# Linear attention with an MLP: k features laid by tokens through DMA block moves and VectorE 32x32 turns instead of TensorE, k features ahead of q, and a last MLP split in token halves

**Profile.** The page is one execution under the profiler, slowest core; times in us unless marked ns, Lnnn a source line. Parts: engine busy times, 40 slices in busy tenths (PEclk is TensorE's granted clock), DMA queues, the critical chain, the costliest instruction groups (busy, mean ns, idle before and its releaser), DMA issues.

```text
span 1380.6 us, 35735 instructions
## 1 busy us (share of the span) xinstructions
PE 1342.5 (97%) x14088; PEld 874.5 (63%) x14088; DVE 999.6 (72%) x2242; ACT 588.5 (43%) x1013; POOL 280.0 (20%) x526
## 2 busy tenths in 40 slices
PE   4899999999999999999999999999999999999987
PEld 2756757566575766757566575766747566575754
DVE  5887776777767687776777767687776777767663
ACT  2756262452615436262352615436262352615421
POOL 3030040501305031040501305031040501305010
PEclk8799999999999999999999999999999999999999
DMA  5101020010202002020020202002020020100000
GB/s 137 32 2 32 3 47 2 9 40 2 47 2 45 4 2 47 2 47 2 3 46 2 47 2 45 4 2 47 2 47 2 2 47 2 32 2 16 2 16 16
DMA packets 86843, 30.66 MB, mean 22 GB/s; under 512 B 68008, under 2 KB 86312, under 8 KB 86696
## 3 DMA queue, kind: packets, MB, share of 16 engines
q1 hardware_dynamic: 86696, 28.33, 9.2%
HBM read 19.93 MB, written 8.39 MB: 21 GB/s over the span
## 4 chain that ended last, share of the span: by engine, by line
PE 96%; DVE 2%; ACT 1%; issue 0%; DMA 0%; SPq 0%; ACTq 0%; DVEq 0%
PE fring L1033 33%; PE ring L991 12%; PE ring L1081 9%; PE fring L1045 8%; PE o_ps L1110 5%; PE ring L1062 5%; PE ring L1138 5%; PE fring L1017 4%; PE s_ps L1128 4%; PE ring L1091 3%; PE o_ps L1115 3%; PE o_ps L1017 2%; PE s_ps L1017 2%; PE fring L1001 1%; DMA wqkv_sb<-in_Wqkv 0%
## 5 line engine op out<-in xcount | busy, mean ns | idle before, releaser
L1033 PE MATMUL fring<-h,w 128*128 128x512 f16 x2048 | 462.6, 380 | 0.0
L1033 PEld LDWEIGHTS fring<-h,w 128*128 128x128 f16 x2048 | 194.1, 98 | 230.3
L745 DVE TENSOR_TENSOR probs<-ring,causal 128x512 f32<-128x512 f32 x256 | 159.3, 684 | 90.3 <-PE ring L1081 90.2
L401 POOL TENSOR_TENSOR rn_t<-rn 128x64 f32<-128x64 f32 x93 | 27.2, 292 | 959.1 <-DVE ssq L707 954.2
L458 ACT ACTIVATE h<-fring 128x512 f16<-128x512 f32 x192 | 113.9, 593 | 234.6 <-PE fring L1033 214.0
L991 PE MATMUL ring<-wqkv_sb,xT 128*128 128x512 f32 (+1 forms) x512 | 175.2, 493 | 5.7 <-DMA wqkv_sb<-in_Wqkv 2.4
L670 DVE SCALAR_TENSOR_TENSOR h<-fring,h 128x512 f16<-128x512 f32 x192 | 130.3, 685 | 63.9 <-ACT h L458 63.0
L879 DVE TENSOR_SCALAR feat<-ring,cst 128x512 f32<-128x512 f32 x128 | 97.8, 806 | 66.7 <-PE ring L1062 66.7
L991 PEld LDWEIGHTS ring<-wqkv_sb,xT 128*128 128x128 f32 x512 | 94.4, 192 | 77.6 <-issue 69.3
L1081 PE MATMUL ring<-feat 64*128 64x128 f32 x2048 | 135.0, 281 | 1.5 <-ACT feat L535 1.1
L1081 PEld LDWEIGHTS ring<-feat 64*128 64x128 f32 x2048 | 121.8, 190 | 11.2 <-issue 8.7
(11 more groups left out here) (131 smaller groups left out, 1736.3 us busy)
## 6 DMA issues: line engine op xcount, KB each, us to landing
x_land<-in_x SPq DMA_DIRECT2D x16, 512.0 KB, 4.3
out<-y SPq DMA_DIRECT2D x16, 512.0 KB, 3.3
x_blocks<-in_x SPq DMA_DIRECT2D x120, 64.0 KB, 3.6
h<-in_k SPq DMA_DIRECT2D x1, 1024.0 KB, 6.7
wqkv_sb<-in_Wqkv SPq DMA_DIRECT2D x1, 768.0 KB, 5.0
h<-in_k SPq DMA_DIRECT2D x1, 512.0 KB, 6.9
bqkv_sb<-in_bqkv SPq DMA_DIRECT2D x1, 384.0 KB, 5.5
om<-in_omega SPq DMA_DIRECT2D x16, 16.0 KB, 3.1
```

Of the source, the lines that this page charges most:

```text
L745: tt(probs[:, 2 * half + odd, :, :], ring[n % RING][:, :].rearrange("p (h t) -> p h t", h=4), causal[:, :].unsqueeze(1).to_broadcast([P, 4 ...
L1033: ins = mm(fring[n % F_RING][:, :], w1[:, k, m * P:(m + 1) * P], h0[:, k, part, :], start=(k + part == 0), stop=(k == HT - 1 and part == 1))
```

**Timings so far.**

- time, median of 3 (us): 1383.24 (1380.83 to 1385.39)
- profiled execution: time, span (us): 1382.29, 1380.6
- TensorE matmul busy: 1342.5 us (97%), 14088 instructions
- VectorE busy: 999.6 us (72%)
- ScalarE busy: 588.5 us (43%)
- GpSimd busy: 280.0 us (20%)
- chain that ended last, by engine: PE 96%; DVE 2%; ACT 1%; issue 0%; DMA 0%
- mean granted TensorE clock: 0.985
- DMA queue of the kernel's transfers: 28.33 MB, 9.2% of 16 engines

**Task.**

```python
qkv = x @ Wqkv + bqkv                       # x: (16, 512, 256) float32
q, k, v = per-head views of qkv             # 16 heads of 16
def _features(x, omega, quad_nodes, quad_weights):
    xn = x / jnp.maximum(jnp.linalg.norm(x, axis=-1, keepdims=True), 1e-12)
    proj = jnp.einsum('bhtd,rhdm->rbhtm', xn, omega)        # R = 2, M = 32: 64 features a head
    arg = jnp.clip(proj * sqrt_2s - s, -20.0, 20.0)
    feat = jnp.exp(arg) / np.sqrt(M) * sqrt(quad_weights)
qf, kf = _features(q), _features(k)
# causal linear attention, chunks of 128 tokens:
kv_cur = cumsum(k_ch * v_ch) + kv_state
k_cur = cumsum(k_ch) + k_state
out_ch = (q_ch . kv_cur) / maximum(q_ch . k_cur, 1e-6)
x = layernorm(x + out @ Wout + bout)
# MLP 256 -> 1024 -> 1024 -> 256, kernels of +1/-1 from booleans, scalars s0, s1, s2:
h = concat([x, -x]); h = relu(s0 * (h @ K0)) * 2; h = relu(s1 * (h @ K1)) * 2; h = s2 * (h @ K2)
x = layernorm(x + h)
```

**Change tried.** The k features are no longer turned by TensorE. SyncE issues 32 SBUF-to-SBUF DMAs a sequence that move 32x128 blocks of k features to other partitions (`move_k`), and VectorE turns 32x32 squares out of them into `kf` (`turn_k`, six of 128x512 a sequence); the copies by ScalarE are gone. So that a block holds tokens of all four tiles, the features are kept in an order of tokens in which neighbours are those of different tiles: the first pass of ScalarE and VectorE writes every fourth element, and `scores` and `causal_sum` read every fourth element. Group order is k before q. `probs` and `o_turned` share memory with `xn` and `sq`. Half an MLP layer goes ahead of each tile's sums, not behind them. The second sequence's x is turned by TensorE too. The last sequence's MLP (`end`) works on two halves of 256 tokens in the four ring banks, with its layernorms and stores by halves. In the diff, lines are left out.

```diff
-GROUPS = ((0, 0), (0, 1), (1, 0), (1, 1))
+    return (36, 41, 42, 43)[c]
...
+GROUPS = ((0, 1), (0, 0), (1, 1), (1, 0))
...
+        kmoved = sb("kmoved", [P, PAIRS, 4, P])
...
-        probs = sb("probs", [P, 4, 4, P])
...
-        o_turned = sb("o_turned", [P, 2 * (2 * P + HD)])
...
+        probs = xn[:, :, :].rearrange("p t (j n) -> p t j n", j=4)
...
+        o_turned = sq[:, :, :].rearrange("p a c -> p (a c)")[:, 0:2 * (2 * P + HD)]
...
-            return feat[:, 4 * half:4 * half + 4, w, :].rearrange("p j (t b i) -> p b j t i", b=4, i=2 * HD)[:, b]
+            return feat[:, 4 * half:4 * half + 4, w, P * b:P * (b + 1)]
...
+        def by_tile(features):
+            return features.rearrange("p j (i t) -> p j t i", t=TT)
...
+            def move_k(a):
+                for half in range(2):
+                    g = 2 * half
+                    for b in range(4):
+                        if b in BY_ACT:
+                            sp.wait_ge(feat_ready, a * 8 + (2 * g + b + 1))
+                        else:
+                            sp.wait_ge(feat_exp, a * (2 * PAIRS) + (4 * g + b + 1))
+                        for fb in range(4):
+                            sp.dma_start(kmoved[32 * b:32 * (b + 1), 4 * half:4 * half + 4, fb, :],
+                                         feat[32 * fb:32 * (fb + 1), 4 * half:4 * half + 4, 1, P * b:P * (b + 1)]
+                                         ).then_inc(k_moved[half], 16)
...
-            load_blocks(1)
             sp.wait_ge(xt_filled, KT)
...
-            sp.wait_ge(x_turned, KT)
+            move_k(0)
             load_blocks(2)
+            sp.wait_ge(xt_filled, KT + KT)
...
-                sp.wait_ge(x_turned, (i + 1) * KT + KT)
+                sp.wait_ge(x_turned, (i + 1) * KT)
                 load_blocks(i + 3)
+                move_k(i + 1)
...
+            for part in range(2):
+                some = slice(part * TT // 2, (part + 1) * TT // 2)
+                sp.wait_ge(last_by_dve, part + 1)
+                sp.wait_ge(last_by_act, part + 1)
+                sp.dma_start(out_v[B - 1][:, some, :], y[:, some, :]).then_inc(stored, 16)
...
-                            act.activation(features(g, j), projected(g, j), ACT.Relu,
+                            act.activation(by_tile(features(g, j)), projected(g, j), ACT.Relu,
...
+                else:
+                    copy_in(following)
...
+                    if f is not None and c in (0, 2):
+                        hidden(6 + c // 2, f)
...
-                        for half in range(2):
-                            n = use_kf(c, half)
-                            filled(act, n, a)
-                            act.activation(kf[:, c, 4 * half:4 * half + 4, :].rearrange("p g f -> p (g f)"),
-                                           ring[n % RING][:, :], ACT.Copy).then_inc(ring_drained[n % RING], 1)
...
+            def turn_k(c, half, a):
+                if c == 0:
+                    dve.wait_ge(k_moved[half], a * 256 + 256)
+                nc.vector.transpose(
+                    kf[:, c, 4 * half:4 * half + 4, :].rearrange("p g (f i) -> p (g f) i", i=32),
+                    kmoved[:, 4 * half:4 * half + 4, :, c:P:TT].rearrange("p g f i -> p (g f) i")
+                    ).then_inc(kf_made[half], 1)
...
-                            ts(features(g, j), projected(g, j), col(NEG_SQRT2S), col(NODE),
+                            ts(by_tile(features(g, j)), projected(g, j), col(NEG_SQRT2S), col(NODE),
...
+                    if f is not None and g == 2:
+                        for c in range(TT - 1):
+                            turn_k(c, 0, a)
                     if f is not None and g < 3:
                         hidden(2 + g, f)
...
-                if f is None:
-                    for k in range(KT):
-                        turn_in(k, following)
...
                         if c < TT - 1:
                             if f is None:
                                 mask(c + 1, 0, a)
+                                for half in range(2):
+                                    turn_k(c, half, a)
+                            elif c == 0:
+                                turn_k(0, 1, a)
+                            if f is not None and c in (0, 2):
+                                hidden(6 + c // 2, f)
                             take_sums(c, a, steps)
                             if f is None:
                                 divide(c, a, steps)
                                 mask(c + 1, 1, a)
                             else:
+                                if c == 0:
+                                    turn_k(1, 1, a)
+                                    turn_k(2, 1, a)
                                 mask(c + 1, 0, a)
                                 mask(c + 1, 1, a)
...
                         hidden(6 + c // 2, f)
+                if f is not None:
+                    dve.wait_ge(stored, f * 16 + 16)
+                    residual2(0, f, steps)
...
-                    dve.wait_ge(stored, f * 16 + 16)
-                    residual2(0, f, steps)
+                    if not more:
+                        layernorm_scales(slice(1, 2), steps, slice(0, TT // 2)).then_inc(ln_scaled, 1)
                     residual2(1, f, steps)
-                if a is not None:
...
-                    layernorm_scales(slice(1, 2), steps).then_inc(ln_scaled, 1)
...
+            def end(f, base):
...
+                turned(0)
+                layernorm_scales(slice(1, 2), steps, slice(TT // 2, TT)).then_inc(ln_scaled, 1)
+                first(0, range(HT))
+                turned(1)
+                first(1, range(HT))
+                layernorm_scales(slice(0, 1), steps).then_inc(ln_scaled, 1)
+                second(0, range(HT))
+                second(1, range(1))
+                dve.wait_ge(stored, f * 16 + 16)
+                sums(0)
+                sums(1)
+                last_row(0)
+                second(1, range(1, HT))
+                sums(2)
+                sums(3)
+                last_row(1)
...
-                tok = slice(c * P, (c + 1) * P)
+                tok = slice(c, T, TT)
...
-            def turn_kf(c, a):
-                for half in range(2):
-                    n = use_kf(c, half)
-                    bank_free(n, a)
...
-                        ins = turn(ring[n % RING][:, j * P:(j + 1) * P], feat[:, 4 * half + j, 1, c * P:(c + 1) * P],
-                                   ident[:, :])
...
-                                     feat[:, p, 0, c * P:(c + 1) * P], start=False, stop=True)
+                                     feat[:, p, 0, c:T:TT], start=False, stop=True)
...
             def add_state(c, a):
                 for half in range(2):
-                    taken(use_kf(c, half), a)
+                    pe.wait_ge(kf_made[half], a * (TT - 1) + c + 1)
...
+                else:
+                    turn_in(following)
...
                 for c in range(TT):
+                    if f is not None:
+                        if c < TT - 1:
+                            hidden1(6 + (c + 1) // 2, f, halves[(c + 1) % 2])
+                        else:
+                            mlp_out(0, f)
                     if a is not None:
-                        if c < TT - 1:
-                            turn_kf(c, a)
...
-                    mlp_out(0, f)
+                if f is not None:
                     mlp_out(1, f)
...
+                    pe.wait_ge(x_turned, (following - 1) * KT)
                     begin(following)
+            def end(f):
...
+                def turned(part):
+                    pe.wait_ge(xln_ready, f * TT + 2 * (part + 1))
+                    for k in range(KT):
+                        n = end_xt(part, k)
+                        bank_free(n, B)
+                        for t in range(TT // 2):
+                            ins = turn(ring[n % RING][:, t * P:(t + 1) * P],
+                                       xln[:, 2 * part + t, k * P:(k + 1) * P], ident[:, :])
+                        ins.then_inc(ring_filled[n % RING], 1)
...
+                def first(part):
...
+                def second(part, tiles):
+                    for m in tiles:
+                        n = end_l1(part, m)
+                        bank_free(n, B)
+                        for k in range(HT):
+                            if m == 0:
+                                taken(end_l0(part, k), B)
+                            for low in range(2):
+                                ins = mm(end_bank(n), w1[:, k, m * P:(m + 1) * P], h0[:, k, low, end_tokens(part)],
+                                         start=(k + low == 0), stop=(k == HT - 1 and low == 1))
+                        ins.then_inc(ring_filled[n % RING], 1)
...
+                turned(0)
+                first(0)
+                turned(1)
+                first(1)
+                second(0, range(HT))
+                second(1, range(1))
+                third(0)
+                second(1, range(1, HT))
```

(176 more changed lines are left out.)

45 lines of the change are left out of this document (20 added, 25 removed).

**Forecast.** TensorE, busy 97% of the span, was taken to bound the kernel. 1383 - 49 (removed turns) + 8 (new waits) + 1 (one more turn of x) - 6 (tail) = 1337 us, range 1322 to 1375 us.

**Effect.** New time over old: 1.2026, so slower.

The changed kernel takes 1663.43 us (median of 4, 1661.02 to 1666.09) against 1383.28 us before (median of 4): 1.2026 times as long, 95% interval 1.2 to 1.2053. It is 280 us slower. Of the runs with an edit that follow, the first four (1552.03, 1387.82, 1506.74 and 1552.79 us) are single executions, and the last two are medians of 4; seven executions of the kernel before ran from 1381.82 to 1385.44 us.

The account below looks back on a forecast made before the run.

Parts of the forecast that it names:

- the removed turns: TensorE's turns of k features in the loop: about 1.0 us a tile, 48 blocks, about 49 us saved.
- the strongest way to end slower: Scores and state products on TensorE: float32 reads at every fourth element stream slower; at half as long again, about 1422 us.
- all slower ends together: Every outcome in which the whole kernel ends slower than before; chance 0.16.
- a whole q group: Moves of k features: the DMAs have a whole q group to land in; no time was added for them.
- VectorE's turns of k: Six added VectorE turns a sequence at about 685 ns: 4.1 us, or 66 us over the run, with room on average.
- a few us: Strided writes by ScalarE and VectorE could add this much more; not in the sum.
- term of 8 us for new waits of TensorE: Three VectorE turns between third and fourth feature groups delay bank draining and q features: 0.5 us a sequence, 8 us.
- tail: Last two stretches, TensorE idle 3.96 and 8.63 us: working by halves should win back about 6 us.

**Why the prediction was wrong: memory reads and writes at every fourth float32 element, and DMAs issued one by one.**

The prediction was 1337 us, with faster at 0.80; the kernel took 1663.43 us against 1383.28. It was right on what bounds the kernel before (TensorE, 97% busy) and about right on what the removed turns are worth, and wrong on the price of what replaced them: float32 matmul reads at every fourth element, which its sum counted as nothing, and 32 DMAs a sequence, which it took to land unnoticed.

**The main cause.** The new order of tokens makes TensorE read the features 16 bytes apart, and such float32 reads run at half speed: a tile's scores take 4.13 us instead of 2.06, eight sums over the state 0.44 instead of about 0.22. That is 4 x 2.07 + 12 x 0.22 = 10.9 us a sequence, 174 us over 16. With these reads as its one edit the kernel before went from 1382.37 to 1552.03 us, 170 us more; with only these reads put back in a row the changed kernel took 1506.74 us, 157 less. The prediction had named this as the strongest way to end slower, but sized it at half as long again (about 1422 us) where it was twice as long, and gave all slower ends together a chance of 0.16. No row of the kernel before showed a strided matmul read, so the step was a guess on the path that bounds the kernel at 97% busy, and it was counted as nothing in the sum. The Trainium skill's page SBUF — State Buffer, section Specifications (TRN2), has the rule: two hits in a 16-byte line are needed for full bandwidth. The runs agree: with the same reads at every second float32, two in 16 bytes, the kernel before took 1387.82 us.

**The moves.** The prediction let the DMAs land during a whole q group (the making of the q features of one half of the heads, 4.7 us in the kernel before). It took no account of their issue. SyncE needs 0.66 us from one to the next of 32 a sequence, so the 16 of one half are out some 10 us after it starts, and it starts behind eight loads of x blocks (5.99 us). VectorE, whose order is fixed, waits with three turns at its head; TensorE idles 8.59 us in a pass and then works some 6 us at half the granted clock; eight MLP matmuls there take 3.60 us instead of 1.90, the strided scores behind them the same 4.13 us as elsewhere. In the last sequence no x blocks are loaded ahead of the moves. The timelines of SyncE's queue and of VectorE there, kernel after (start, duration, group, idle before):

```profile
1445.01 21.23 SPq L390 DMA_DIRECT2D kmoved<-feat  x32
```

```profile
1457.38 3.03 DVE L829 STREAM_TRANSPOSE kf<-kmoved 128x512 f32<-128x512 f32 x3 [1.81 <-DMA kmoved<-feat]
```

There VectorE waits 1.81 us for them, not 6.94, and TensorE 3.49. From the first issue to VectorE's first turn it is 12 us in both sequences (1348.39 to 1360.34, 1445.01 to 1457.38): that is the price of 16 single issues and one landing, and the loads ahead only set when it begins. Neither part was removed by itself. Without the moves the changed kernel took 1552.79 us, 111 us less.

**VectorE's turns and the writes.** VectorE's turns of k were priced at 685 ns, from turns that read in a row; reading every fourth element they take 1074 ns. The first pass over the features, which writes every fourth element, was said to add "a few us" and takes 1269 ns instead of 773 on ScalarE and 1182 instead of 806 on VectorE. The term of 8 us for new waits of TensorE covered neither. With the moves left out and the matmul reads in a row the changed kernel took 1390.53 us, and 1337.03 us when these writes and turns went in a row too: the two are worth 53.5 us. Of that, 43 us lie in fourteen loop passes (83.2 against 80.1 us each; the pass looked at has 2.69 us of TensorE waits with the strides and none without), and 10 us before the first, where the first sequence's attention runs alone.

**What held.** With the moves left out and everything laid in a row, the changed kernel took 1337.03 us, the predicted number, with what the sum had counted: turns of k features gone from TensorE, the new turns on VectorE in the same place, the new end. There a loop pass is 80.1 us instead of 82.9, so 2.7 us less; the removed turns had been put at about 3.1 (49 us over 16 sequences). The end saved 4 us (58.0 to 53.9 us after the last loop work), against 6 predicted. That the total agrees to the microsecond is partly luck: the allowance of 8 us for waits in the passes was not needed, and turns and tail gave less than said. Nor is it a kernel that could be used: without the moves k is not in the state, and with reads in a row a block of 32x128 no longer holds tokens of all four tiles.

The way from one time to the other, by runs that differ in one step each (the kernel before here is the median of its seven executions beside them):

| step | time (us) | difference |
|---|---|---|
| kernel before | 1384.30 | |
| the change, all in a row, no moves | 1337.03 | -47.3 |
| + strided writes and strided VectorE turns | 1390.53 | +53.5 |
| + strided matmul reads | 1552.79 | +162.3 |
| + the moves of k by 512 DMAs | 1663.43 | +110.6 |

The sizes depend a little on the order: the matmul reads are 170 us on the kernel before, and 157 us when they alone are put back in a row. Not tried: issuing the moves from another engine or as fewer DMAs, so how much of the 111 us a better issue would give back stays open. Nor were the strided writes and the strided turns of VectorE parted by a run of their own; only their durations are.

**What to carry to other kernels.**

A layout is a cost of every engine that touches it: before a change that makes float32 operands 16 bytes apart, price each read and write of them at up to double, on the bounding engine first, and see whether a gap of 8 bytes would do. A move to DMA is priced by when the last issue that the consumer needs leaves the queue and then lands, not by one landing time: count the issues, and what stands ahead of them on the same engine. When the sum has a step that no row shows, on the engine that bounds the kernel, its chance belongs in the forecast at its full size.

**What the runs showed of the hardware.**

- Float32 matmul operands: one of 64x128 with its weights, both from SBUF, has a median of 272 ns in a row, 276 ns at every second element and 412 ns at every fourth; weight loads 188, 193 and 328 ns. In a stream of them the rate halves (2.06 to 4.13 us for 32). With weights in a row (128x32) and only the moving operand at every fourth element, the median goes from 273 to 401 ns and eight take 0.44 us instead of 0.22.
- At every fourth element the rate is the same at either clock: 14 of the score matmuls were in flight within 1.70 us at a granted clock of 0.50, and 14 within 1.70 us at 1.00; 32 of them took 4.13 us both where the clock was at half for the first part and where it was full throughout. In a row, 32 took 2.06 us at full clock, and 2.92 us where most of them ran at half.
- Writing 128x512 float32 from PSUM at every fourth element: ScalarE 1269 ns against 773, VectorE 1182 against 806. A 32x32 turn of 128x512 on VectorE: 1074 ns with reads at every fourth element, 681 ns in a row.
- SyncE issued SBUF-to-SBUF DMAs of 64 KB 0.66 us apart (the issue itself has a median of 0.60 us), and one landed 2.0 us after its issue; so 16 in a row take five landing times to issue.
- In a wait of 8.59 us TensorE's granted clock fell to 0.50 half-way and stayed there until some 6 us behind the wait. In the last sequence, with a wait of 3.49 us, it was still 1.00 for 1 us of work behind the wait and then 0.50 from 1462.0 to about 1465.5 us. With one of 1.66 us it stayed at 1.00.
